# A two-layer graph network: every loop written out, gathers indexed from the resident table, and receiver rows zeroed with a quarter of the DMAs

## The chip, the cores and the metric

The kernel runs on one core of one Trainium2 chip. The number that counts is the device time of one execution in microseconds (us). It was taken three times for the kernel before the change: 5358.9, 5358.65 and 5354.03 us, so the median is 5358.65 us. One further execution was recorded instruction by instruction; it took 5373.23 us, and every row of the trace below comes from that one.

## The reference

The reference is a graph network of two layers over 12500 nodes with 64 features and 200000 edges, which come sorted by receiver (`dst`). Each layer is followed by a residual sum and a layer normalisation.

```python
# layer 0: graph attention, 4 heads of 16
h    = (x @ W_node).reshape(n, H, HD)
attn = a_src_node[src] + a_dst_node[dst] + edge_attr @ W_edge
attn = jnp.where(attn >= 0, attn, NEG_SLOPE * attn)
attn = softmax of attn over the edges of one receiver
out  = sum over the edges of a receiver of h[src] * attn,  y = layernorm(out + h)
x    = layernorm(x + y)
# layer 1: messages of a two-layer perceptron
h        = relu(concat(x[src], x[dst], edges) @ W1 + b1)
messages = h @ W2 + b2
new      = segment mean of messages over a receiver + (x @ Wn + bn)
x        = layernorm(x + new)
```

## The kernel before

The kernel is written as one program for each engine, in that engine's own order; the programs meet through semaphores (`wait_ge`, `then_inc`). The edges are padded to 128 lanes of 1568, and lane p (a partition) holds 1568 consecutive edges, so that a sum over one receiver's edges is a scan along a lane. The nodes are handled as 10 chunks (NK) of 10 nodes (NC) in each partition.

The program has five stages, one after the other. First come tables and counts (node projections, and the number of edges of each node). Then layer 0 goes over the edges in 49 turns (K0) of 32 columns (C0): GpSimd fetches the sender's row of each edge with one indirect DMA for each column of 128 edges (L472, in `gather0`), into a ring of 4 slots (`G0`). VectorE waits for a slot (L1157), makes scores, peaks and weights, multiplies (L1178) and scans (L1183), and ScalarE writes the rows out in edge order for a store by SyncE (L355). Meanwhile SyncE fills `recv_term`, the receiver rows of layer 1, with zeros (L349, two DMAs of 1 MB in each turn). A node stage follows, in which GpSimd gathers the last row of each node (L521) and scatters its new terms to each node's first edge (L526).

Layer 1 goes over the edges again, in 98 turns (K1) of 16 columns (C1). In each turn GpSimd issues 16 gathers (L562) into a ring of 4 slots (`G1`), and before it may refill a slot it waits for `relu_done` of the turn 4 before and for `ix1_ready`, which says that ScalarE has copied that turn's indices into a small buffer `ix` (L781). SyncE loads the turn's receiver rows (L407) and edge features (L410) and stores the rows of the turn before (L402). ScalarE transposes the receiver rows (L916), VectorE scans them (L1329), TensorE multiplies the edge features with W1 and adds the scanned rows by a product with the identity (both recorded at L607, the helper of every matmul, called from `edge1`), VectorE adds TensorE's result to the gathered rows in two halves (L1362), ScalarE takes the relu (L937), and VectorE and ScalarE scan and transpose the result for the store (L921). The last stage gathers each node's last row again and finishes the nodes.

```python
pool.wait_ge(ix1_ready, gather_turn)
pool.wait_ge(relu_done, free_turn)
pool.reg_add(gather_turn, gather_turn, 1)
pool.reg_add(free_turn, free_turn, 1)
gather1(slot)
```

## Time and profile before

| what | value |
|---|---|
| median of 3 executions | 5358.65 us (5354.03 to 5358.9) |
| the profiled execution | 5373.23 us, of which 5371.5 us is the span from the first to the last instruction |
| TensorE matmul busy | 1858.0 us (35%) |
| VectorE busy | 2217.9 us (41%) |
| ScalarE busy | 1736.1 us (32%) |
| GpSimd busy | 3503.4 us (65%) |
| mean granted TensorE clock | 0.610 of full speed |
| DMA | 198251 packets, 621.81 MB, mean 116 GB/s |

The profile names the engines PE (TensorE), PEld (its weight loads), DVE (VectorE), ACT (ScalarE), POOL (GpSimd) and SP (SyncE, which only issues DMAs here; SPq is its queue). The time in brackets behind an instruction is how long its engine had nothing to do just before, and what ended that: another engine's instruction, a DMA, "issue" (nothing that the trace shows) or "remote" (a signal that the trace ties to no instruction). A stage's bound is the engine that others wait for in that stage, which the share of busy time over the whole span does not tell.

### The profile page before, as it was taken

The page shows a single profiled execution, that of the slowest core. Times are in us where ns is not written, and L with a number is a line of the kernel's source. Part 1 is how long each engine was busy: PE and PEld are TensorE (multiplying, and loading weights), DVE is VectorE, ACT ScalarE, POOL GpSimd, SP SyncE. Part 2 cuts the span into 40 slices and gives each one's busy share as a digit, 9 for nine tenths or more (in the row PEclk, how much of TensorE's full clock was granted, in tenths as well). Part 3 has the DMA queues.
Part 4 walks back from the last instruction along what each step waited for, and adds up shares of the span by engine and source line. Part 5 has one row for each costly group of instructions (what it writes and reads, how often), then busy time and mean ns, then how long its engine had stood idle before and what let it go on. Part 6 is the DMA issues. An engine that isn't in the chain of part 4 may idle for free.

```text
span 5371.5 us, 22866 instructions
## 1 busy us (share of the span) xinstructions
PE 1858.0 (35%) x4147; PEld 825.9 (15%) x4147; DVE 2217.9 (41%) x2972; ACT 1736.1 (32%) x1403; POOL 3503.4 (65%) x3561
## 2 busy tenths in 40 slices
PE   4530000000000000004664455545555545545546
PEld 2210000000000000003441111111111111111126
DVE  3344222222222222225543465545555645455445
ACT  2423111111111111112223454544544545445431
POOL 5557777777777777774557566666665666666644
PEclk7865555555555555555556677767776767667665
DMA  3015333333333333332223344444444434444421
GB/s 111 7 54 188 107 105 105 105 105 105 105 105 105 105 106 105 105 102 63 89 100 105 128 155 136 156 131 153 144 137 139 158 130 151 134 145 152 133 100 54
DMA packets 198251, 621.81 MB, mean 116 GB/s; under 512 B 69963, under 2 KB 72462, under 8 KB 153808
## 3 DMA queue, kind: packets, MB, share of 16 engines
q1 hardware_dynamic: 84688, 443.79, 22.2%
q0 software_dynamic: 113280, 177.74, 14.1%
q8 instruction: 7, 0.11, 0.0%
q14 instruction: 20, 0.16, 0.0%
q10 hardware_dynamic: 256, 0.00, 0.0%
HBM read 328.11 MB, written 293.29 MB: 116 GB/s over the span
## 4 chain that ended last, share of the span: by engine, by line
POOL 29%; another core or an unknown queue 23%; issue 20%; DVE 15%; PE 10%; ACT 2%; DMA 1%; SPq 0%; DVEq 0%; ACTq 0%; POOLq 0%
POOL edge_arena L472 27%; DVE node_arena L1329 11%; PE ps L607 9%; POOL edge_arena L484 1%; ACT node_arena L800 1%; DVE edge_arena L1362 1%; DVE node_arena L1347 0%; DMA node_arena<-recv_term 0%; DMA table<-node_arena 0%; PE ps L688 0%; POOL edge_arena L562 0%; DVE node_arena L1339 0%; ACTq L936 0%; ACT L846 0%
## 5 line engine op out<-in xcount | busy, mean ns | idle before, releaser
L562 POOL DMA_INDIRECT edge_arena<-table1s,ix x1568 | 1483.9, 946 | 832.8 <-issue 507.1
L472 POOL DMA_INDIRECT edge_arena<-table,ix x1440 | 1494.0, 1037 | 501.8 <-issue 501.8
L1329 DVE TENSOR_TENSOR_SCAN node_arena<-ps,node_arena 128x510 f32<-128x510 f32 (+1 forms) x980 | 945.9, 1040 | 86.9 <-issue 62.4
L607 PE MATMUL ps<-node_arena,ident 128*128 128x512 f32 x784 | 740.4, 1101 | 327.0 <-issue 210.1
L607 PE MATMUL ps<-w1e_bd,edge_terms 128*128 128x512 f32 x784 | 507.8, 799 | 798.7 <-DVE edge_arena L1362 481.4
L607 PE MATMUL ps<-we_bd,edge_terms 128*128 128x32 f32 x392 | 93.6, 404 | 1885.9 <-issue 1468.8
L1362 DVE TENSOR_TENSOR edge_arena<-edge_arena,ps 128x1024 f32<-128x1024 f32 x196 | 238.9, 1220 | 1030.2 <-remote 854.7
L1157 DVE TENSOR_TENSOR score<-edge_arena,node_wide 128x128 f32<-128x128 f32 x49 | 18.6, 379 | 1467.5 <-DMA edge_arena<-table,ix 1451.1
L937 ACT ACTIVATE node_arena<-edge_arena 128x2048 f32<-128x2048 f32 x98 | 374.6, 3823 | 667.1 <-issue 661.2
L916 ACT ACTIVATE node_arena<-node_arena 128x2048 f32<-128x2048 f32 x98 | 375.3, 3830 | 548.7 <-DMA node_arena<-recv_term 500.3
L812 ACT ACTIVATE ps<-expo 128x128 f32<-128x128 f32 x49 | 13.8, 281 | 1403.0 <-issue 1341.9
L607 PEld LDWEIGHTS ps<-we_bd,edge_terms 128*128 128x128 f32 x392 | 87.2, 328 | 1892.3 <-issue 1551.8
L921 ACT ACTIVATE edge_arena<-node_arena 128x2048 f32<-128x2048 f32 x98 | 370.9, 3785 | 15.9 <-DVE node_arena L1329 15.9
L607 PEld LDWEIGHTS ps<-w1e_bd,edge_terms 128*128 128x128 f32 x784 | 187.4, 251 | 1180.8 <-issue 608.8
L607 PEld LDWEIGHTS ps<-node_arena,ident 128*128 128x128 f32 x784 | 198.4, 266 | 796.6 <-issue 624.2
L521 POOL DMA_INDIRECT node_arena<-rows,end_ix x200 | 189.5, 948 | 192.7 <-DMA rows<-edge_arena 73.3
L825 ACT ACTIVATE edge_arena<-node_arena 128x2048 f32<-128x2048 f32 x49 | 189.7, 3872 | 319.7 <-issue 176.3
L1183 DVE TENSOR_TENSOR_SCAN node_arena<-ps,node_arena 128x2244 f32<-128x2244 f32 x49 | 236.7, 4831 | 4.4
L607 PE MATMUL ps<-node_arena 128*128 128x512 bf16 (+1 forms) x800 | 172.6, 371 | 142.1 <-ACT node_arena L800 66.0
L1178 DVE TENSOR_TENSOR node_arena<-edge_arena,ps 128x2048 f32<-128x2048 f32 x49 | 187.8, 3833 | 0.0
L489 POOL DMA_INDIRECT dst_term<-a_dst,start_idx x100 | 105.5, 1055 | 120.8 <-DVE start_idx L1080 80.0
L800 ACT ACTIVATE node_arena<-ps,node_half 128x1057 bf16<-128x1057 f32 x100 | 114.3, 1144 | 203.7 <-remote 142.0
(200 smaller groups left out, 2109.0 us busy)
## 6 DMA issues: line engine op xcount, KB each, us to landing
recv_term<-zeros SPq DMA_DIRECT2D x98, 1024.0 KB
node_arena<-recv_term SPq DMA_DIRECT2D x98, 1024.0 KB
rows<-edge_arena SPq DMA_DIRECT2D x98, 1024.0 KB
rows<-edge_arena SPq DMA_DIRECT2D x49, 1152.0 KB
edge_arena<-table,ix POOLq DMA_INDIRECT x1568
edge_terms<-e32g_d SPq DMA_DIRECT2D x98, 256.0 KB
edge_arena<-table1s,ix POOLq DMA_INDIRECT x1568
edge_terms<-e16g_d SPq DMA_DIRECT2D x49, 256.0 KB
```

What stands on the lines that cost most here:

```text
L472: pool.indirect_dma_start(G0[slot][:, u, :], None, table0, bass.IndirectOffsetOnAxis(ap=ix[slot][:, u:u + 1], axis=0)).then_inc(gathered0[ ...
L521: pool.indirect_dma_start(RG[r][:, b, :], None, rows, bass.IndirectOffsetOnAxis(ap=end_ix[r][:, b:b + 1], axis=0)).then_inc(done[r], 16)
L562: pool.indirect_dma_start(G1[slot][:, u, :], None, table1s, bass.IndirectOffsetOnAxis(ap=ix[slot][:, u:u + 1], axis=0)).then_inc(gathered1 ...
L607: return pe.matmul(out_, lhsT, rhs, start=start, stop=stop)
L825: act.activation(heads(R0[par][:, :, 0:D]), F0_h[par][:, :, 0:HD, 1:T0], ACT.Copy)
L916: act.activation(F1_f[XF1[r]][:, :, 1:T1].rearrange("p f t -> p t f"), X1, ACT.Copy).then_inc(xf_ready, 1)
L921: act.activation(H1[r], F1_f[HF1[r]][:, :, 1:T1].rearrange("p f t -> p t f"), ACT.Copy).then_inc(rows1_ready, 1)
L937: act.activation(F1_f[HF1[r]][:, :, 1:T1].rearrange("p f t -> p t f"), G1[s], ACT.Relu).then_inc(relu_done, 1)
L1178: tt(F[:, :, 0:HD, 1:T0], G[:, :, 0:D].rearrange("p t (h d) -> p h d t", d=HD), wide(weight.unsqueeze(2), [P, H, HD, C0]), ALU.mult).then_ ...
L1183: scan(F0[par], decay, F0[par], 0.0, ALU.mult, ALU.add).then_inc(scanned0, 1)
L1329: last = scan(F[:, lo:hi], hold[:, 0:hi - lo], F[:, lo:hi], 0.0, ALU.mult, ALU.add)
L1362: tt(pre, pre, ps[:, 2 + 2 * h:4 + 2 * h, :].rearrange("p a b -> p (a b)"), ALU.add).then_inc(half_used[h], 1)
```

## The change

Every hardware loop becomes a loop of the program that writes the kernel, so that each turn's instructions stand in the code once for each turn, with constant addresses and constant numbers to wait for. The index buffers `ix`, ScalarE's copies into them and the semaphores `ix0_ready` and `ix1_ready` go; a gather reads its indices from the column of `src_idx`, the table of all sender indices, that is in SBUF all along. The zeros for `recv_term` are written by one DMA of 4 MB in every second turn of layer 0 (its source is the same 1 MB of zeros four times), and the last one by 2 MB; the waits for the zeros count 25 DMAs in place of 98. POOL's counters for its loops and the waits for `nodes_ready` inside them go as well. Matmuls, vector operations, the other DMAs and the order among them on each engine stay.

The lists of instructions as they stand in each program grow: PE from 593 to 2603, DVE from 806 to 2874, ACT from 358 to 1160, POOL from 763 to 3565 and SP from 213 to 521.

The loops not shown in the diff change in the same way as those shown (node stage, final stage, ACT, PE and DVE loops of both layers).

```diff
@@ -143,7 +143,6 @@
         carry0 = sb("carry0", [P, ROW])
         carry1 = sb("carry1", [P, D])
         lane_rows = sb("lane_rows", [P, ROW])
-        ix = [sb(f"ix{s}", [P, C0], I32) for s in range(4)]
         end_ix = [sb(f"end_ix{r}", [P, NC], I32) for r in range(2)]
         start_ix = [sb(f"start_ix{r}", [P, NC], I32) for r in range(2)]
 
...
             def chunk0(c, slot, it):
 
                 par = slot % 2
-                for z in range(2):
-                    sp.dma_start(recv_flat[:, bass.ds(c * (2 * ZERO_COLS) + z * ZERO_COLS, ZERO_COLS)],
-                                 zeros[:, :]).then_inc(recv_zeroed, 16)
+                if c % 2 == 0:
+                    n = 4 if c + 1 < K0 else 2
+                    at = c * (2 * ZERO_COLS)
+                    sp.dma_start(recv_flat[:, at:at + n * ZERO_COLS].rearrange("p (z w) -> p z w", w=ZERO_COLS),
+                                 zeros[:, :].unsqueeze(1).to_broadcast([P, n, ZERO_COLS])).then_inc(recv_zeroed, 16)
                 sp.wait_ge(edge_mm, c + 1)
                 if not (isinstance(c, int) and c + 2 >= K0):
                     sp.dma_start(edge_terms[par][:, :, :], e16g[:, bass.ds(c * 4 + 8, 4), :]).then_inc(e16_in[par], 16)
                 sp.wait_ge(rows0_ready, c + 2)
                 sp.dma_start(rows0_p[:, bass.ds(c * C0, C0), :], R0[par]).then_inc(rows0_stored[par], 16)
 
-            with sp.Fori(0, (K0 - 5) // RING0) as it:
+            for it in range(0, (K0 - 5) // RING0):
                 for slot in range(RING0):
                     chunk0(it * RING0 + slot, slot, it)
             for c in range(K0 - 5, K0):
...
                     store1(c - 1, 1 - s % 2)
 
             chunk1(0, 0, stores=False)
-            with sp.Fori(0, K1 // RING1 - 1) as it:
+            for it in range(0, K1 // RING1 - 1):
                 for i in range(RING1):
                     chunk1(it * RING1 + (i + 1), (i + 1) % RING1)
             for c in range(K1 // RING1 * RING1 - RING1 + 1, K1):
...
 
             for r in range(2):
                 pool.dma_start(scrap[:, 56 + 4 * r:60 + 4 * r], zeros[:, 0:4]).then_inc(pds_scattered[r], 16)
-            gather_turn = pool.alloc_register("gather_turn")
-            free_turn = pool.alloc_register("free_turn")
-            out_turn = pool.alloc_register("out_turn")
-
-            def gather0(slot):
+
+            def gather0(c):
                 for u in range(C0):
-                    pool.indirect_dma_start(G0[slot][:, u, :], None, table0,
-                                            bass.IndirectOffsetOnAxis(ap=ix[slot][:, u:u + 1], axis=0)).then_inc(gathered0[slot], 16)
-
+                    pool.indirect_dma_start(G0[c % RING0][:, u, :], None, table0, bass.IndirectOffsetOnAxis(
+                        ap=src_idx[:, c * C0 + u:c * C0 + u + 1], axis=0)).then_inc(gathered0[c % RING0], 16)
+
+            pool.wait_ge(src_in, 16)
             for r in range(TABS):
                 pool.wait_ge(tab_st[r], 16 * len(range(r, len(TABG), TABS)))
 
...
             pool.wait_ge(nodes_ready, 1)
             scatter_terms(0, 1)
             gather_columns(C0 + SPREAD * NK, RING0 * C0)
-            pool.reg_mov(gather_turn, RING0 + 1)
-            pool.reg_mov(free_turn, 1)
-            with pool.Fori(0, (K0 - 1) // RING0 - 1) as it:
-                for slot in range(RING0):
-                    pool.wait_ge(nodes_ready, 1)
-                    pool.wait_ge(ix0_ready, gather_turn)
-                    pool.wait_ge(g0_free, free_turn)
-                    pool.reg_add(gather_turn, gather_turn, 1)
-                    pool.reg_add(free_turn, free_turn, 1)
-                    gather0(slot)
-            pool.wait_ge(ix0_ready, K0)
-            pool.wait_ge(g0_free, K0 - 4)
-            gather0(0)
+            for c in range(RING0, K0):
+                pool.wait_ge(g0_free, c - RING0 + 1)
+                gather0(c)
 
 
             def gather_last(r, rows, RG, done):
...
             pool.wait_ge(arena_free, 1)
             pool.indirect_dma_start(lead, None, table1d,
                                     bass.IndirectOffsetOnAxis(ap=ends_i[:, 0:1], axis=0)).then_inc(lane_recv_in, 16)
-            for slot in range(RING1):
-                pool.wait_ge(ix1_ready, slot + 1)
-                gather1(slot)
-            pool.reg_mov(gather_turn, RING1 + 1)
-            pool.reg_mov(free_turn, 1)
-            with pool.Fori(0, K1 // RING1 - 1) as it:
-                for slot in range(RING1):
-                    pool.wait_ge(nodes_ready, 1)
-                    pool.wait_ge(ix1_ready, gather_turn)
-                    pool.wait_ge(relu_done, free_turn)
-                    pool.reg_add(gather_turn, gather_turn, 1)
-                    pool.reg_add(free_turn, free_turn, 1)
-                    gather1(slot)
-            for c in range(K1 // RING1 * RING1, K1):
-                pool.wait_ge(ix1_ready, c + 1)
-                pool.wait_ge(relu_done, c - RING1 + 1)
-                gather1(c % RING1)
+            for c in range(K1):
+                if c >= RING1:
+                    pool.wait_ge(relu_done, c - RING1 + 1)
+                gather1(c)
 
 
             for r in range(2):
                 pool.wait_ge(rows1_stored[r], 16 * (K1 // 2 + 1))
-            for r in range(2):
-                pool.wait_ge(end1_ix_ready, r + 1)
-                gather_last(r, rows1, RG1, rg1_in)
-            pool.reg_mov(gather_turn, 3)
-            with pool.Fori(0, NK // 2 - 1) as it:
-                for r in range(2):
-                    pool.wait_ge(nodes_ready, 1)
-                    pool.wait_ge(end1_ix_ready, gather_turn)
...
                     if g % 2:
                         last.then_inc(edge1_mm, 1)
 
-            with pe.Fori(0, K1 // RING1) as it:
+            for it in range(0, K1 // RING1):
                 for s in range(RING1):
                     edge1(it * RING1 + s, s, it)
             for c in range(K1 // RING1 * RING1, K1):
...
                         last = mm(o, carry_sel[:, b, :], carry1[:, :], False, True)
                 last.then_inc(agg_mm, 1)
 
-            with pe.Fori(0, NK // 2) as it:
+            for it in range(0, NK // 2):
                 for r in range(2):
                     node1(it * 2 + r, r, it)
 
 
         @block.scalar
         def _(act):
-            def ix_copy(slot, cols, width, ready):
-                act.activation(ix[slot][:, 0:width], src_idx[:, cols], ACT.Copy).then_inc(ready, 1)
-
             for s in range(2):
                 act.sem_inc(row_free[s], 1)
             act.sem_inc(pss_out, 2)
...
                 act.wait_ge(scanned0, c + 1)
                 act.activation(decay_h[:, :, :, 1:T0], expo[:, 1, :, :].unsqueeze(2).to_broadcast([P, H, HF, C0]),
                                ACT.Exp).then_inc(decay_ready, 1)
-                if copies:
-                    ix_copy(slot, bass.ds(c * C0 + RING0 * C0, C0), C0, ix0_ready)
                 if holds:
                     hold(c + 2, par)
                 act.wait_ge(scanned0, c + 2)
```

First place: SP in a turn of layer 0, before. `recv_term<-zeros` is the zeroing, `edge_terms<-e16g_d` the load of edge features, `rows<-edge_arena` the store; ISA rows are a wait or register work.

```order
L349 ISA
L349 DMA recv_term<-zeros 128x2048
L349 ISA
L349 DMA recv_term<-zeros 128x2048
L351 REGISTER_ALU
L353 ISA [waits edge_mm]
L353 DMA edge_terms<-e16g_d 128x512
L354 REGISTER_ALU
L355 ISA [waits rows0_ready]
L355 DMA rows<-edge_arena 128x2304
```

The same engine after the change, two turns.

```order
L348 DMA recv_term<-zeros 128x4x2048
L352 DMA edge_terms<-e16g_d 128x512 [waits edge_mm]
L354 DMA rows<-edge_arena 128x2304 [waits rows0_ready]
L352 DMA edge_terms<-e16g_d 128x512 [waits edge_mm]
L354 DMA rows<-edge_arena 128x2304 [waits rows0_ready]
```

Ten rows of one turn have become five for two turns: each wait now stands on the DMA itself, and the zeros come in one DMA ahead of the first turn of a pair.

Second place: SP in a turn of layer 1, before. `node_arena<-recv_term` loads receiver rows, `edge_terms<-e32g_d` edge features, and `rows<-edge_arena` stores the turn before.

```order
L407 ISA [waits xf_ready]
L407 DMA node_arena<-recv_term 128x2048
L409 ISA
L410 ISA [waits edge1_mm]
L410 DMA edge_terms<-e32g_d 128x512
L402 ISA [waits rows1_ready]
L402 DMA rows<-edge_arena 128x2048
L406 REGISTER_ALU
```

The same engine after the change, from the last DMA ahead of layer 1 through its first turns.

```order
L397 DMA node_arena<-recv_term 128x2048 [waits arena_free,pds_sc1,pds_sc0]
L406 DMA node_arena<-recv_term 128x2048 [waits xf_ready]
L409 DMA edge_terms<-e32g_d 128x512 [waits edge1_mm]
L406 DMA node_arena<-recv_term 128x2048 [waits xf_ready]
L409 DMA edge_terms<-e32g_d 128x512 [waits edge1_mm]
L401 DMA rows<-edge_arena 128x2048 [waits rows1_ready]
```

The order of the three DMAs is the same; the register rows between a store and the next load of receiver rows are gone.

Third place: POOL at the gathers of layer 1, before, with the loop's entry.

```order
L562 DMA edge_arena<-table1s,ix 128x128 [waits ix1_ready]
L562 DMA edge_arena<-table1s,ix 128x128 x15
L576 UNCONDITIONAL_BRANCH
L581 ISA [waits relu_done,ix1_ready,nodes_ready]
L562 DMA edge_arena<-table1s,ix 128x128 x16
```

The same place after the change, from the last scatter of the node stage.

```order
L511 DMA recv_term<-node_arena,start_ix 200704x128 x9
L540 DMA node_arena<-table1d,ends_i 128x128 [waits pds_st1,pss_st1,arena_free,pds_st0,pss_st0]
L533 DMA edge_arena<-table1s,src_idx 128x128 x64
L533 DMA edge_arena<-table1s,src_idx 128x128 [waits relu_done]
L533 DMA edge_arena<-table1s,src_idx 128x128 x15
```

The first 64 gathers (4 turns) now follow each other with no wait, and each later turn waits for `relu_done` alone.

## Rows read from the trace of the kernel before

**Rows 1.** Windows by stage: span, busy time and count per engine, clock, DMA share, GB/s.

```profile
345.00:2420.00 2075.00, 94.69 (x395) 87.92 (x395) 552.93 (x561) 344.52 (x382) 1554.46 (x1502) 0.50 0.36 111
2815.00:5166.00 2351.00, 1232.46 (x1560) 383.33 (x1560) 1228.16 (x1466) 1136.22 (x482) 1483.94 (x1569) 0.71 0.43 141
```

**Rows 2.** Groups by line: count, busy, mean ns, then idle before and what ended it.

```profile
L562 POOL DMA_INDIRECT edge_arena<-table1s,ix x1568 | 1483.9, 946 | 832.8 <-issue 507.1 <-ACT ix L781 294.7 <-ACT node_arena L937 30.9
L472 POOL DMA_INDIRECT edge_arena<-table,ix x1440 | 1494.0, 1037 | 501.8 <-issue 501.8
```

**Rows 3.** Waits of DVE in layer 0: us in total, times, longest.

```profile
DVE score L1157 <- DMA edge_arena<-table,ix: 1418.5, 43, 34.0
```

**Rows 4.** Timeline of a layer-0 turn: start, duration, instruction, idle before in brackets.

```profile
1034.49 0.95 POOL L472 DMA_INDIRECT edge_arena<-table,ix  x1 [0.30 <-issue]
1036.92 2.65 POOL L472 DMA_INDIRECT edge_arena<-table,ix  x1 [1.48 <-issue]
...
1051.06 1.79 POOL L472 DMA_INDIRECT edge_arena<-table,ix  x1 [0.30 <-issue]
...
1036.07 3.83 DVE L1178 TENSOR_TENSOR node_arena<-edge_arena,ps 128x2048 f32<-128x2048 f32 x1
...
1052.83 3.50 SPq L349 DMA_DIRECT2D recv_term<-zeros  x2
```

**Rows 5.** The last turn of layer 0, written out already before the change.

```profile
2380.22 1.94 POOL L472 DMA_INDIRECT edge_arena<-table,ix  x1 [0.36 <-issue]
...
2394.36 1.79 POOL L472 DMA_INDIRECT edge_arena<-table,ix  x1 [0.30 <-issue]
...
2393.95 1.38 SPq L349 DMA_DIRECT2D recv_term<-zeros  x2
```

**Rows 6.** POOL's timeline in layer 1, some of the gathers that it waited for.

```profile
2965.19 0.94 POOL L562 DMA_INDIRECT edge_arena<-table1s,ix  x1 [9.96 <-issue]
...
4068.89 0.94 POOL L562 DMA_INDIRECT edge_arena<-table1s,ix  x1 [11.31 <-ACT ix L781]
...
5060.50 0.95 POOL L562 DMA_INDIRECT edge_arena<-table1s,ix  x1 [4.24 <-ACT node_arena L937]
...
5091.95 0.95 POOL L562 DMA_INDIRECT edge_arena<-table1s,ix  x1 [11.74 <-ACT ix L781]
```

**Rows 7.** PE, DVE and ACT around one of these waits.

```profile
4037.07 7.60 PE L607 MATMUL ps<-node_arena,ident 128*128 128x512 f32 x8 [1.37 <-DVE node_arena L1329]
...
4061.44 1.22 DVE L1362 TENSOR_TENSOR edge_arena<-edge_arena,ps 128x1024 f32<-128x1024 f32 x1 [19.47 <-remote]
...
4064.18 3.83 ACT L937 ACTIVATE node_arena<-edge_arena 128x2048 f32<-128x2048 f32 x1 [9.15 <-issue]
4067.81 0.21 ACT L781 ACTIVATE ix<-src_idx 128x16 int32 x1
```

**Rows 8.** Waits of DVE in layer 1.

```profile
DVE edge_arena L1362 <- remote: 854.7, 80, 23.0
```

**Rows 9.** SP's stores and loads in layer 1: in the loop, then in written-out turns.

```profile
4078.58 0.35 SPq L402 DMA_DIRECT2D rows<-edge_arena  x1
4080.42 0.68 SPq L407 DMA_DIRECT2D node_arena<-recv_term  x1
...
5117.35 0.35 SPq L402 DMA_DIRECT2D rows<-edge_arena  x1
5117.74 0.43 SPq L407 DMA_DIRECT2D node_arena<-recv_term  x1
```

**Rows 10.** Waits of DVE in the counts stage.

```profile
DVE node_arena L1064 <- PE ps L607: 35.4, 38, 3.2
DVE node_arena L1064 <- issue: 7.5, 11, 1.0
```

**Rows 11.** DMA queues that bring code, over the whole span.

```profile
q8 instruction: 7, 0.11, 0.0%
q14 instruction: 20, 0.16, 0.0%
```

More of the change, by code:

```diff
@@ L383, in _ @@
             node_rows(0, 0)
-            with sp.Fori(0, NK // 2 - 2) as it:
+            for it in range(0, NK // 2 - 2):
                 for r in range(2):
@@ L715, in _ @@
             carry(1)
-            with pe.Fori(0, NK // 2 - 1) as it:
+            for it in range(0, NK // 2 - 1):
                 for r in range(2):
@@ L962, in _ @@
             turned(0, 0)
-            with act.Fori(0, NK // 2 - 1) as it:
+            for it in range(0, NK // 2 - 1):
                 for r in range(2):
@@ L1044, in _ @@
             STEPSC = 6
-            with dve.Fori(0, NK // 2) as it:
+            for it in range(0, NK // 2):
                 for r in range(2):
@@ L1406, in _ @@
             choose(0, sel1_ready)
-            with dve.Fori(0, NK // 2 - 1) as it:
+            for it in range(0, NK // 2 - 1):
                 for r in range(2):
```

83 lines of the change are left out of this document (28 added, 55 removed).

## The prediction

> **What bounds the kernel now.** I read the windows by stage first, then the groups by line and the waits, and the timelines last. Two stages hold 4426 of the 5371.5 us of the span: layer 0 with 2075 us and layer 1 with 2351 us [rows 1]. In both the reader should look at POOL, busy 1554 and 1484 us, where DVE is busy 553 and 1228.
>
> In layer 0, DVE waits 1418.5 us for gathers [rows 3], and POOL waits for nobody: all idle time of its gathers is "issue" [rows 2]. A plain gather is 0.95 us with 0.30 idle before it [rows 4], so 32 make 32 x 1.25 = 40.0 us a turn. The group gives (1494.0 + 501.8) / 45 = 44.35 us [rows 2]. The timeline shows where the other 4.35 go: the gather that meets DVE's L1178 takes 2.65 with 1.48 idle, 2.88 more than a plain one, the next ones are a little long too, and one near SP's DMAs takes 1.79, 0.84 more [rows 4]. The register work of POOL's loop has no share, since the ordinary gap of 0.30 stands at every gather.
>
> In layer 1, POOL's floor is 98 x 16 x 1.25 = 1960 us, and the stage takes 2351. POOL's gathers there have 832.8 us of idle time [rows 2]. Of it 1568 x 0.30 = 470.4 is the ordinary gap, so 362.4 us are stops. In the timeline, 23 stops are over 8 us: from the first with 9.96 to the last with 11.74 [rows 6] they hold 280.6 us, or 273.7 without the ordinary gaps. What is left, 362.4 - 273.7 = 88.7 us, are short stops such as the one of 4.24 [rows 6].
>
> A long stop looks like this. PE's last products for a turn, begun at 4037.07, last 7.60 and so end at 4044.67, yet DVE's add that needs them begins at 4061.44, after a wait of 19.47 for a "remote" signal [rows 7]. POOL had stopped issuing at 4068.89 - 11.31 = 4057.58 [rows 6]. So PE's signal came 16.8 us after PE was done, and 3.9 us after POOL had fallen silent. All such waits of L1362 hold 854.7 us, 80 times [rows 8]. I read it so: while POOL issues without pause, PE's signals arrive late; the ring runs full, POOL stops, the signals come, and the next cycle begins. POOL's stop is then paid for by the signals, not by the loops.
>
> **The change part by part.** The sum is made against the profiled execution, 5373.23 us (1.73 around its span), 14.6 us or 0.27% above the median of 5358.65.
>
> *Loops of layer 0, written out: 0.* SP's, DVE's, ACT's and PE's register work lies beside POOL's issue, and if that cover went, POOL's floor would still be 40.0 a turn. The last turn is written out already, and it has the same two long gathers, 1.94 and 1.79 [rows 5]. SP's part is bounded by 0.84 x 49 = 41 us either way: gone, or doubled by the larger DMA. I take 0, as the written-out turn shows.
>
> *Zeros by a quarter of the DMAs: 0.* SP spends 3.50 us on two in a loop turn and 1.38 in the written-out one [rows 4, 5]. Nobody waits behind SP there, since DVE waits for gathers. The bytes are the same 100 MB. A burst of 4 MB may delay gathers on their way, but POOL does not wait for their landing and its ring is 4 turns deep, 4 x 44.35 = 177 us; only a burst in the last turn would show. This is inside the 41 us above.
>
> *ScalarE's index copies gone: 0.* A gather waits for the copy by name, but the relu ahead of it begins at 4064.18 and lasts 3.83, so it ends at 4068.01, and the copy begins at 4067.81 and ends at 4068.02 [rows 7]. The relu is next in line and ends at the same moment. The bound is 23 long stops by the copy's 0.21, 5 us.
>
> *SP's register work in layer 1: -44.* From the store of rows to the next load of receiver rows SP takes 4080.42 - 4078.58 = 1.84 us in the loop and 5117.74 - 5117.35 = 0.39 in the written-out turns [rows 9]. The 1.45 us saved lie on the path load, transpose, scan, product, add, relu. Over 98 turns that is 142 us, but only stops that POOL makes can be won, and in a long stop PE's late signal is what ends last, so nothing is won there. That leaves the short stops, 88.7 us at most and nothing at least. Some of them are refills of a ring that was just emptied by a long stop, which a shorter path does not touch, so I take the middle, 44.
>
> *PE's, DVE's and ACT's loops in layer 1: 0.* The matmuls, their waits and their signals are as many as before, and so are the gathers that hold the signals up. The long stops stay. From below, all 273.7 us could go; from above, rival C.
>
> *Counts stage: -7.* In the counts DVE waits 7.5 us for "issue", which is what a loop's registers look like, and 35.4 for PE [rows 10]. I take 7, between 0 and 43.
>
> *Node and final stages, POOL's counters: 0.* Their gathers are issued in the same way, and the gap at each is the ordinary one.
>
> *More code.* The lists grow from 593 + 806 + 358 + 763 + 213 = 2733 to 10723 instructions. The code of before came in 27 packets [rows 11]; by the same proportion, it would be 106. The nearest price for a gather held up is the 2.88 us of rows 4. POOL has 2802 of the 7990 added instructions, so 28 of the 79 added packets: between 0 and 28 x 2.88 = 81 us. I take 0, because both layers' code is read in one direction by engines that spend about 1 us on an instruction.
>
> The 27 packets also say that a loop, once loaded, was not loaded again on each of its passes, of which layer 1 alone has 24 on each engine [rows 11]. The Trainium skill ("Runtime: NRT & Kernel Launch", section "Instruction fetch mechanics") says that code is streamed ahead in order, mostly hidden, and that a taken branch to a page not held makes an engine wait, for which reason kernels prefer unrolling. By its first half more code costs 0 and not 81; by its second half these loops would have paid at each pass, which the 27 packets don't bear out, so no gain is entered for it.
>
> The sum is -44 - 7 = -51: 5373.23 - 51 = 5322 for an execution like the profiled one, and 5358.65 - 51 = 5307 beside the median.
>
> **The rivals.**
>
> A. Nothing moves. SP's time is won, but a short stop saved only brings the next long one forward: POOL then waits the 362.4 us all the same. For it speaks that PE's signals decide; against it, that some short stops end with the relu and no late signal [rows 6]. Only the counts' 7 us remain: 5352.
>
> B. The long stops shrink. If PE's signals are late because other engines' register work fills the same path, taking that work away helps them. For it: SP's own time between two DMAs falls by 1.45. Against it: POOL's gathers, which the silence at 4057.58 points to, stay. All would give 5307 - 274 = 5033; half, 5170, which I take.
>
> C. Slower. A short stop is today a pause in which signals get through. If the quicker path removes it, POOL issues for longer without pause, and the signals are held for longer. The wait of L1362 is 854.7 / 80 = 10.7 us in the mean and 23.0 at the longest [rows 8]. If in half of the 23 cycles it becomes the longest, that costs 11.5 x 12.3 = 141 us: 5307 + 141 = 5448. It decides as soon as POOL's runs between stops grow by more than a turn's 20 us.
>
> D. Slower by code that arrives late at POOL, as bounded above: 5307 + 81 = 5388.
>
> **How the numbers follow.** The forecast has a chance of 0.48, A 0.17, B 0.13, C 0.14 and D 0.08. The forecast's own range is from 5358.65 - 89 - 43 = 5227 to 5359. The range over the cases goes from 5190 (near half of B) to 5425 (all of D, the smaller half of C). About 0.2% (11 us) is what a measurement of this kernel can tell from no change. Faster by more than that: B and nearly all of the forecast, 0.59. Within it: A and the small end of the forecast, 0.19. Slower: C and D, 0.22.
>
> **What would show it.** In the profile of the changed kernel L472's group should again make about 44 us a turn, and layer 0 about 2075. SP's step from store to load in layer 1 should be about 0.4. POOL's idle time in layer 1 should be near 790, with L1362's "remote" still above 700 and some 23 stops over 8 us; their releaser should read L937, since the copy is gone. A layer 0 below 2030 or above 2120 would refute the first zero; a "remote" far below 700, or stops that vanish, would be B; more idle time at L1362 than now would be C; gaps of POOL near instruction packets would be D.

## The result and the profile after

The changed kernel takes 5339.03 us in the median of 17 executions (5314.75 to 5358.81), against 5358.9 us for the kernel before in the same number (5344.19 to 5382.39). The ratio is 0.9963, with a 95% interval of 0.9950 to 0.9975: about 20 us faster, where 51 were forecast. In two groups of the experiments below the same kernel gave 0.9939 (0.9925 to 0.9953) and 0.9955 (0.9935 to 0.9976), 28 and 26 us.

First the page of the changed kernel: two groups of POOL's gathers (layer 1 at L533, layer 0 at L468), DVE's add (L1298), and the queues that bring code.

```profile
L533 POOL DMA_INDIRECT edge_arena<-table1s,src_idx x1568 | 1480.8, 944 | 812.0 <-issue 469.3
L468 POOL DMA_INDIRECT edge_arena<-table,src_idx x1440 | 1501.8, 1043 | 495.8 <-issue 495.8
L1298 DVE TENSOR_TENSOR edge_arena<-edge_arena,ps 128x1024 f32<-128x1024 f32 x196 | 238.6, 1218 | 1037.1 <-remote 892.8
q8 instruction: 33, 0.54, 0.0%
q14 instruction: 75, 0.61, 0.0%
```

Beside [rows 2], layer 0's gathers make (1501.8 + 495.8) / 45 = 44.39 us a turn, where they made 44.35. POOL's idle time in layer 1 went from 832.8 to 812.0. DVE waits as long for PE's signals as before, 892.8 us against the 854.7 of [rows 8]. Four times as much code came in, in 108 packets for the 27 of [rows 11].

The next rows are one long stop in the changed kernel, to be set beside [rows 6, 7]: PE, DVE, ACT, SP and POOL around the same gather of POOL.

```profile
4024.20 7.50 PE L558 MATMUL ps<-node_arena,ident 128*128 128x512 f32 x8 [1.39 <-DVE node_arena L1265]
4047.95 1.22 DVE L1298 TENSOR_TENSOR edge_arena<-edge_arena,ps 128x1024 f32<-128x1024 f32 x1 [18.86 <-remote]
4050.01 1.22 DVE L1298 TENSOR_TENSOR edge_arena<-edge_arena,ps 128x1024 f32<-128x1024 f32 x1 [0.84 <-remote]
4051.32 3.83 ACT L875 ACTIVATE node_arena<-edge_arena 128x2048 f32<-128x2048 f32 x1 [16.82 <-issue]
4050.01 0.33 SPq L409 DMA_DIRECT2D edge_terms<-e32g_d  x1
4050.39 0.43 SPq L401 DMA_DIRECT2D rows<-edge_arena  x1
4050.86 0.43 SPq L406 DMA_DIRECT2D node_arena<-recv_term  x1
4055.41 0.94 POOL L533 DMA_INDIRECT edge_arena<-table1s,src_idx  x1 [12.60 <-ACT node_arena L875]
```

By its record PE is done at 4024.20 + 7.50 = 4031.70, POOL falls silent at 4055.41 - 12.60 = 4042.81, and DVE gets PE's signal at 4047.95: the stop is as it was. Two things in it are new or were overlooked. The gather starts 0.26 us after the relu's end (4051.32 + 3.83 = 4055.15); before it was 4068.89 - 4068.01 = 0.88. The same holds over the stage: 0.27 us in 41 of the 42 turns that POOL stopped for, and 0.88 in 37 of 39 before. And SP's three DMAs follow each other at the moment when the late signal arrives: SP itself had been waiting for it, at the load of edge features (L409). That load waits for PE's signal alone, and DVE's second add for nothing else either, so it is PE's signal that is late and not the landing of the gathers.

Not every late signal waits for POOL to stop, though. Of DVE's 78 waits that make the 892.8 us, 42 (476 us) end while POOL goes on issuing; of the 80 in the kernel before, 38 (411 of 854.7 us).

The stages, measured from one gather of POOL to another: the node stage from the end of layer 0's last gather to layer 1's first, layer 1 from there to the first gather of the last stage, and the last stage from there to the end. "Late" is DVE's idle time before its add that reads "remote". The kernels with names of their own are told of below. Each row is one profiled execution, the ratio is that of the timed ones.

| kernel | ratio to before | node stage | layer 1 | last stage | late |
|---|---|---|---|---|---|
| before | 1 | 395.1 | 2368.0 | 188.1 | 855 |
| before_again | (one execution) | 412.5 | 2345.3 | 191.1 | 814 |
| changed | 0.9963 | 395.4 | 2345.1 | 179.9 | 893 |
| after_again | 0.9939 | 395.9 | 2372.2 | 178.0 | 888 |
| after_third | 0.9955 | 396.6 | 2352.8 | 179.8 | 821 |
| sp_loop | 0.9934 | 395.3 | 2342.3 | 177.1 | 874 |
| sp_only | 1.0024 | 416.1 | 2385.8 | 190.6 | 877 |
| l1_loops | 0.9956 | 396.7 | 2366.9 | 177.9 | 883 |
| ix_back | 0.9995 | 395.7 | 2388.3 | 177.3 | 909 |
| copy_dead | 0.9905 | 395.8 | 2320.4 | 177.7 | 822 |
| ix_only | 1.0004 | 411.8 | 2354.1 | 195.1 | 858 |
| node_loops | 0.9982 | 411.5 | 2330.2 | 183.9 | 836 |
| node_only | 0.9966 | 396.3 | 2384.0 | 180.4 | 855 |
| zeros_back | 0.9937 | 396.1 | 2335.8 | 179.3 | 791 |

Layer 1 differs by 27 us between three executions of the changed kernel. A difference of 20 us there cannot be read from one pair of profiles; the ratios, each from 5 to 23 executions, have to carry it. The changed kernel itself was timed on the chip of sp_loop, sp_only, ix_back, ix_only and zeros_back (after_again) and on that of l1_loops (after_third), but not beside node_loops, copy_dead and node_only; what these are compared with is its ratio from other groups.

### The profile page after: what moved, and what is told of

Same layout as the page of the kernel before. It is cut to its first block, busy times and chain, and to the rows that moved or that the text cites. A ratio compares the mean times of both kernels' runs of the same rounds, so it can differ in the third digit from the quotient of the medians.

```text
span 5337.3 us, 18081 instructions
## 1 busy us (share of the span) xinstructions
PE 1853.8 (35%) x4131; PEld 818.9 (15%) x4147; DVE 2214.3 (41%) x2972; ACT 1727.7 (32%) x1256; POOL 3508.4 (66%) x3561
## 4 chain that ended last, share of the span: by engine, by line
POOL 30%; another core or an unknown queue 22%; issue 18%; DVE 14%; PE 11%; ACT 3%; ACTq 1%; DMA 1%; SPq 0%; DVEq 0%; POOLq 0%
POOL edge_arena L468 28%; PE ps L558 11%; DVE node_arena L1265 10%; DVE edge_arena L1298 2%; POOL edge_arena L479 1%; ACTq L874 1%; ACT node_arena L745 1%; ACT node_arena L875 1%; POOL dst_term L484 0%; DVE node_arena L1283 0%; ACT edge_arena L859 0%; DMA table<-node_arena 0%; POOL edge_arena L533 0%; DVE carry_sel L1147 0%
## 5 line engine op out<-in xcount | busy, mean ns | idle before, releaser
L533 POOL DMA_INDIRECT edge_arena<-table1s,src_idx x1568 | 1480.8, 944 | 812.0 <-issue 469.3
L468 POOL DMA_INDIRECT edge_arena<-table,src_idx x1440 | 1501.8, 1043 | 495.8 <-issue 495.8
L1298 DVE TENSOR_TENSOR edge_arena<-edge_arena,ps 128x1024 f32<-128x1024 f32 x196 | 238.6, 1218 | 1037.1 <-remote 892.8
L768 ACT ACTIVATE edge_arena<-node_arena 128x2048 f32<-128x2048 f32 x49 | 189.7, 3871 | 323.6 <-DVE node_arena L1119 230.8
L511 POOL DMA_INDIRECT recv_term<-node_arena,start_ix x100 | 97.5, 975 | 118.7 <-ACT node_wide L814 91.2
```

The source lines that it names most:

```text
L468: pool.indirect_dma_start(G0[c % RING0][:, u, :], None, table0, bass.IndirectOffsetOnAxis(ap=src_idx[:, c * C0 + u:c * C0 + u + 1], axis=0 ...
L533: pool.indirect_dma_start(G1[c % RING1][:, u, :], None, table1s, bass.IndirectOffsetOnAxis(ap=src_idx[:, c * C1 + u:c * C1 + u + 1], axis= ...
L768: act.activation(heads(R0[par][:, :, 0:D]), F0_h[par][:, :, 0:HD, 1:T0], ACT.Copy)
L1298: tt(pre, pre, ps[:, 2 + 2 * h:4 + 2 * h, :].rearrange("p a b -> p (a b)"), ALU.add).then_inc(half_used[h], 1)
```

## The experiments

Two theories stood against each other at first. Theory S is the forecast's: SyncE's register work in layer 1 was on the path. Theory H is the other half of the forecast's own reading: PE's signals, held while POOL issues, set the time of layer 1 and hide the rest. Each ratio is to the kernel before, on the same chip; all edits are to the changed kernel unless the text says "before".

### SyncE's loop: put back, and taken out alone

```diff
# sp_loop, in the changed kernel (sp_only does the reverse in the kernel before)
-            for it in range(0, K1 // RING1 - 1):
+            with sp.Fori(0, K1 // RING1 - 1) as it:
                 for i in range(RING1):
                     chunk1(it * RING1 + (i + 1), (i + 1) % RING1)
```

> The changed kernel with SyncE's loop over the turns of layer 1 put back, all else as changed. Theory S (the gain of about 20 us is SyncE's register work in layer 1): the ratio to the kernel before goes back to about 1.000, and POOL's stops in layer 1 grow by 20 us or more. Rival H (what decides layer 1 is PE's signals, held while POOL issues, and SyncE's time is hidden behind them): the ratio stays near the changed kernel's 0.996, although the step from SyncE's store to its load is 1.8 us again in place of 0.4.

Measured 0.9934 (0.9921 to 0.9947); the changed kernel gave 0.9939 on the same chip.

> The kernel before with one part of the change: SyncE's loop over the turns of layer 1 written out, all else as before. Theory S, the forecast's own term: 44 us less, a ratio of 0.992. Theory I (SyncE's time is hidden behind PE's late signals): the ratio is 0.999 to 1.001, with the step from store to load at 0.4 us all the same.

Measured 1.0024 (1.0009 to 1.0038). Written out, SyncE's loop wins nothing, and theory S falls. Rows of the kernel before show why. The first is SP's wait in layer 1 (us in total, times, longest), then come SP's DMAs at the long stop of [rows 7].

```profile
SPq L410 <- remote: 893.2, 41, 31.5
...
4063.03 0.33 SPq L410 DMA_DIRECT2D edge_terms<-e32g_d  x1
4063.56 0.35 SPq L402 DMA_DIRECT2D rows<-edge_arena  x1
4064.22 0.33 SPq L407 DMA_DIRECT2D node_arena<-recv_term  x1
```

Where POOL stops, the step from store to load was 4064.22 - 4063.56 = 0.66 us already; over the stage it was 0.60 us in the median of the 22 that fall into a long stop, and 3.53 in the 69 outside of any stop. The 1.84 of [rows 9] is from a quick turn, in which POOL does not stop. ScalarE does wait for SP there, and its transposes wait for these loads for less in the changed kernel, 301 us in place of 500. But the load stands behind L410, which waits for PE's late signal. The 95 steps fall from 263 to 40 us in all, and SP waits for more than that at the same place in the changed kernel:

```profile
SPq L409 <- remote: 1344.5, 42, 43.5
```

### The loops of layer 1 on all four engines

l1_loops makes the same edit on SP, PE, ACT and DVE at once (`chunk1`, `edge1`, `turn1`, `turn1`).

> The changed kernel with the loops of layer 1 put back on SyncE, TensorE, ScalarE and VectorE; the copies stay gone, and GpSimd's gathers, the node stage and the last stage stay written out. Theory I (layer 1's gain is the copies): the ratio is that of the changed kernel, 0.994 to 0.996. Rival L (the written-out loops of layer 1 are needed for the gain): 0.998 to 1.001.

Measured 0.9956 (0.9940 to 0.9971), with 0.9955 for the changed kernel in the same group (after_third). The loops of layer 1 on these four engines are worth nothing that can be measured.

> The changed kernel beside them: 0.993 to 0.998, with a node stage of 395 us and a last stage of 177 to 182.

> The changed kernel once more, beside the others of this group on one chip. Its ratio was 0.9963 (0.9950 to 0.9975), so between 0.993 and 0.998 is expected.

Both came out within that.

### The index copies

```diff
# ix_back (layer 1 shown; layer 0 in the same way)
+                pool.wait_ge(ix1_ready, c + 1)
                 for u in range(C1):
-                        ap=src_idx[:, c * C1 + u:c * C1 + u + 1], axis=0))
+                        ap=ix[c % RING1][:, u:u + 1], axis=0))
...
                 act.activation(..., G1[s], ACT.Relu).then_inc(relu_done, 1)
+                if c + RING1 < K1:
+                    ix_copy(s, slice((c + RING1) * C1, ...), C1, ix1_ready)
# copy_dead: the same, without the wait and the new index operand in layer 1
```

> The changed kernel with ScalarE's index copies put back in both layers, so that each turn's gathers wait for the copy and read their indices from the small buffer. If the copies cost nothing, as forecast, the ratio stays near 0.996. If the first gather of a turn was held by them (0.2 us in some 40 stops, and more by a copy that comes late), the ratio goes up by 0.002 or more.

Measured 0.9995 (0.9984 to 1.0007), with 0.9934 and 0.9937 for sp_loop and zeros_back in the same group and 0.9939 for the changed kernel on this chip: putting the copies back takes the gain away, some 0.6%. ACT's relu and copy and POOL's next two gathers in ix_back:

```profile
4045.13 3.83 ACT L891 ACTIVATE node_arena<-edge_arena 128x2048 f32<-128x2048 f32 x1 [19.95 <-issue]
4048.76 0.21 ACT L738 ACTIVATE ix<-src_idx 128x16 int32<-128x16 int32 x1
...
4049.72 0.94 POOL L539 DMA_INDIRECT edge_arena<-table1s,ix  x1 [15.38 <-ACT ix L738]
4052.15 0.94 POOL L539 DMA_INDIRECT edge_arena<-table1s,ix  x1 [1.48 <-issue]
```

Relu and copy end at 4048.96 and 4048.97, as the forecast said of the kernel before, and yet the gather starts 0.76 us after the relu, against 0.26 in the changed kernel. What the forecast compared were the recorded ends; the gather is held for longer than they say. Also, the second gather after a stop has a gap of 1.48 in place of 0.30 in some turns: 8 times in the kernel before, 7 in ix_back, once in the changed kernel. By the kernel before: 39 stops x (0.88 - 0.26) = 24 us, and 7 x 1.2 = 8 us of gaps, 32 in all; by the 25 stops of ix_back itself it is 25 x 0.50 + 7 x 1.2 = 21 us. The table agrees in the mean: layer 1 takes 2374 us in its five rows whose gathers wait for copies, and 2347 in the nine others.

> The changed kernel with ScalarE's index copies made again in both layers; in layer 1 no gather waits for them or reads them. If what the copies cost is the wait for their signal (0.5 to 0.6 us later than the relu's, at each of some 40 stops), the ratio is that of the changed kernel, 0.994 to 0.996. If it is ScalarE's time or the small buffer's writing, the ratio is the 0.9995 of the kernel in which gathers wait for the copies.

Measured 0.9905 (0.9873 to 0.9938). The copies of layer 1 are made and cost nothing, if no gather waits for them or reads them. So not ScalarE's time but the wait or the reading of a buffer just written is what costs; these two were not parted. Whether this kernel is even faster than the changed one is not shown: its interval meets that of after_again (0.9925 to 0.9953), which is from another group and chip.

```diff
# ix_only, in the kernel before
-            with pool.Fori(0, K1 // RING1 - 1) as it:
...
-                    pool.wait_ge(ix1_ready, gather_turn)
-                    pool.wait_ge(relu_done, free_turn)
...
+            for c in range(K1):
+                if c >= RING1:
+                    pool.wait_ge(relu_done, c - RING1 + 1)
+                gather1(c)
...
-                    ix_copy(s, bass.ds(c * C1 + RING1 * C1, C1), C1, ix1_ready)
```

> The kernel before with one part of the change: in layer 1 the gathers take their indices from the resident table and ScalarE's copies are gone, with GpSimd's gathers of that stage written out; every other loop, layer 0 and the zeroing stay. Theory I (the gain is the index copy: in the kernel before a stopped gather starts 0.88 us after the relu's end, in the changed one 0.27): the 39 stops x 0.61 us are 24 us, so the ratio is that of the changed kernel, 0.994 to 0.996, and the relu-to-gather step is 0.27 us. Theory L (the gain is the other engines' written-out loops): the ratio is 0.999 to 1.001.

Measured 1.0004 (0.9990 to 1.0019): a miss for theory I. The relu-to-gather step is 0.27 us there, as expected, and layer 1 took 2354.1 us, but the kernel as a whole is no faster. So the copies cost some 0.6% where all else is written out, and nothing measurable where all else is in loops (both on one chip). What takes the gain back in the second case was not found; the profiled execution, of 5375.59 us where the median of the twelve is 5389.56, need not show it.

### The loops of the node stage and of the last stage

```diff
# node_loops, in the changed kernel: on SP, PE, ACT and DVE (one of eight shown)
-            for it in range(0, NK // 2 - 2):
+            with dve.Fori(0, NK // 2 - 2) as it:
                 for r in range(2):
                     node0(it * 2 + (r + 1), 1 - r, it + r, it + 1)
# node_only, in the kernel before: the reverse, with POOL's loops written out as well
```

> The kernel before, profiled once more, to see how much its stages vary from one execution to the next. Theory N (its node stage, with loops, takes 395 us in one execution and 412 to 416 in others, so loops cost time there): the node stage, from the last gather of layer 0 to the first of layer 1, takes 395 to 416 us and the last stage 188 to 195. Theory I (the gain lies in layer 1's index copies): layer 1 takes 2365 to 2390 us against 2336 to 2372 in the kernels without copies. Both can hold.

It took 5356.84 us, with a node stage of 412.5 us and a last stage of 191.1, as theory N has it; its layer 1 took 2345.3, less than theory I asked.

> The changed kernel with the loops of the node stage and of the last stage put back on SyncE, TensorE, ScalarE and VectorE; both edge stages, the gathers and the zeroing stay as changed. Theory N: the last stage goes from 178 to 190 us and the node stage from 395 to between 395 and 412, so the ratio goes up by 0.002 to 0.005 against the changed kernel's 0.994 to 0.996. Rival, the forecast's own reading (loops cost nothing in these two stages): the ratio stays.

Measured 0.9982 (0.9958 to 1.0005), with a node stage of 411.5 and a last stage of 183.9. The node stage is longer, as theory N has it, but the ratio parts nothing: its interval holds both 1 and values of the changed kernel.

> The kernel before with one part of the change: all loops of the node stage and of the last stage written out, on all five engines; both edge stages, the index copies and the zeroing as before. Theory N (the loops of these two stages cost about 17 and 12 us): the node stage takes 395 us, the last stage 177 to 183, and the ratio is 0.994 to 0.997. Rival (their worth is noise between executions): 0.999 to 1.001.

Measured 0.9966 (0.9944 to 0.9988). So these loops, forecast at nothing, are worth about 0.3% in the kernel before, some 18 us. ix_back has them written out too, with the same short stages, and gains nothing (0.9995), so what these loops are worth does not carry over from one kernel to the next. POOL's stop before a chunk's scatters, and before a gather of the last stage, in before_again:

```profile
2588.92 1.00 POOL L526 DMA_INDIRECT recv_term<-node_arena,start_ix  x1 [12.07 <-issue]
...
5225.45 0.94 POOL L521 DMA_INDIRECT node_arena<-rows,end_ix  x1 [4.42 <-ACT end_ix L959]
```

The same two places in the changed kernel:

```profile
2595.30 1.00 POOL L511 DMA_INDIRECT recv_term<-node_arena,start_ix  x1 [9.10 <-ACT node_wide L814]
...
5216.39 0.94 POOL L506 DMA_INDIRECT node_arena<-rows,end_ix  x1 [3.09 <-ACT end_ix L895]
```

Here POOL's burst is short (10 gathers and 10 scatters of a chunk), and POOL waits for the other engines' chain of one chunk. The stops shown are longer by 3 us for a chunk and by 1.3 in the last stage; that the loops' register work on that chain makes the difference is inferred from the edits, and no row shows it. The first profile of the kernel before showed 9.2 at this stop and a node stage of 395.1; four of five profiles with loops show 411 to 416, and all fifteen without them 394 to 397. The forecast had looked at the one execution in five that had none of it. In node_loops POOL's own loops stay written out and the node stage is as long as with all of them (411.5), so it is not POOL's loop. Which of the other four it is was not parted.

### The zeroing

zeros_back writes two DMAs of 1 MB in every turn again, as the minus lines of the change's diff.

> The changed kernel with the receiver rows zeroed by two DMAs of 1 MB in every turn again. If the zeroing is hidden behind POOL, as forecast, layer 0 stays at about 44.4 us a turn and the ratio near 0.996. If larger DMAs hold gathers up (rival), layer 0 gets faster by some us a turn pair and the ratio falls below 0.994; if fewer DMAs had won time, it goes up towards 1.000.

Measured 0.9937 (0.9914 to 0.9960), with 44.4 us a turn in layer 0: hidden, as forecast.

### PE's late signals

```diff
# half_gathers                                   # and DVE waits for half as many
-                for u in range(C1):
+                for u in range(0, C1, 2):
# pause_land, after each turn's gathers
+                pool.wait_ge(gathered1[c % RING1], (c // RING1) * (16 * C1) + 16 * C1)
# pause_turn, after each turn's gathers
+                pool.memset(zeros[:, :], 0.0).then_inc(paused, 1)
+                pool.wait_ge(paused, c + 1)
# land_24 (land_32 with 32), after each gather
+                    if (c * C1 + u + 1) % 24 == 0:
+                        pool.wait_ge(gathered1[c % RING1], (c // RING1) * (16 * C1) + 16 * (u + 1))
# land_24_fill, behind that wait
+                        pool.memset(zeros[:, :], 0.0).then_inc(paused, 1)
+                        pool.wait_ge(paused, (c * C1 + u + 1) // 24)
```

> The changed kernel with only every second gather of layer 1 issued (the other half of the rows is left out), so POOL issues for 10 us a turn and not 20. Theory H (PE's signals arrive late only while POOL issues without pause): DVE's add waits on PE's signals by far less than the 893 us of the changed kernel, below 200, and the stage falls from 2345 us to 98 x 15 = 1470. Rival (the signals are late because PE itself or its queue is slow): the waits stay above 500 us and the stage above 1900.

One execution took 4502.48 us, and layer 1 took 1513.3. DVE's waits in that stage:

```profile
DVE edge_arena L1298 <- PE ps L558: 89.2, 56, 4.0
...
DVE edge_arena L1298 <- remote: 18.8, 2, 9.6
```

With POOL issuing for 10 us of a turn, PE's signals are prompt, as theory H has it, and a turn takes 1513.3 / 98 = 15.4 us. But half of the gathered bytes are gone as well. pause_land keeps them:

> The changed kernel with a pause of POOL after each turn's gathers of layer 1 in which it does nothing: it waits until the rows of that turn have landed, 2 us or more. The pause in which it filled a tile gave 0.9889, but left DVE's wait for PE's signals at 790 us. Theory H1 (filling a tile holds the signals too, so an idle pause lets more of them through): the remote wait falls below 500 us and the ratio below 0.985. Theory H2 (a pause of about 2 us is too short, whatever POOL does in it): the remote wait stays above 700 us and the ratio lies between 0.986 and 1.000.

Layer 1 took 2483.7 us, 25.3 a turn. Its six timed executions lay between 5309 and 5469 us, too far apart for a ratio, and the profiled one is the longest of them; what the shortest looks like no trace shows. DVE's add and POOL's gathers in its profile, and four rows of one turn:

```profile
L1299 DVE TENSOR_TENSOR edge_arena<-edge_arena,ps 128x1024 f32<-128x1024 f32 x196 | 230.4, 1217 | 1242.6 <-DMA edge_arena<-table1s,src_idx 1242.6
L533 POOL DMA_INDIRECT edge_arena<-table1s,src_idx x1568 | 1479.5, 944 | 983.0 <-DMA edge_arena<-table1s,src_idx 533.5 <-issue 449.5
...
4013.87 0.94 POOL L533 DMA_INDIRECT edge_arena<-table1s,src_idx  x1 [5.70 <-DMA edge_arena<-table1s,src_idx]
4021.35 7.42 PE L559 MATMUL ps<-node_arena,ident 128*128 128x512 f32 x8
4028.80 0.33 SPq L409 DMA_DIRECT2D edge_terms<-e32g_d  x1
4028.84 0.94 POOL L533 DMA_INDIRECT edge_arena<-table1s,src_idx  x1 [0.30 <-issue]
```

There is no "remote" left at all: DVE waits for gathers alone, and POOL pauses 533.5 / 98 = 5.4 us a turn. DVE's wait for gathers could hide a late signal, but SP's load, which waits for PE's signal alone, shows that there is none: PE is done at 4021.35 + 7.42 = 4028.77, and the load starts 0.03 us later, although POOL has been issuing since 4013.87. It is 0.03 us in all 94 turns that have this wait. In the changed kernel it is up to 30.9 us, 886 in all. So it is POOL's issuing without a long enough pause, not the number of gathers or bytes, that holds PE's signals. In five of the six executions the pause costs more than it gives (5416 us and more). Theory H1 holds for the wait and not for the ratio, and as the pause was not 2 us long, the run does not tell an idle pause from a longer one. The other kernels look for a shorter one.

> The changed kernel with a pause of GpSimd after the gathers of each turn of layer 1: it fills a tile that is not used any more with zeros, 1.8 us, and waits for that. Theory H (PE's signals are held while POOL issues, and a pause lets them through): the long stops go, a turn takes 20.0 + 2.2 = 22.2 us in place of 23.9, and the stage falls by up to 160 us: a ratio of 0.966. Rival (a pause of 2 us is too short to let signals through): the stops stay and the pauses are added in part, so the stage grows by up to 98 x 2.2 = 216 us, less what the stops give back: a ratio of 0.995 to 1.03.

Measured 0.9889 (0.9869 to 0.9910), with a layer 1 of 2326.2 us and 790.3 us still late. It is faster than the changed kernel (0.9939 on this chip), less than theory H said: the stops over 8 us got fewer, 11 for 20, and did not go.

> The changed kernel with GpSimd waiting after every 32nd gather of layer 1 (two turns) until that gather has landed, which took 5.3 us where it was done in every turn and left no late signal of PE. Theory H (the signals are held by issuing that lasts; a pause of 5 us in 40 lets them through): no long stops, two turns in 40 + 5.3 us, a stage of 98 x 22.7 = 2220 us in place of 2345, a ratio near 0.972. Rival (40 us of issuing are too long): some stops stay, the stage takes 2300 to 2400 us and the ratio is 0.985 to 1.005.

Measured 0.9984 (0.9970 to 0.9998), with a layer 1 of 2364.3 us and 828.2 us late. The pause was not the expected 5.3 us but about 2 (1.77 and 2.24 in two places); after 40 us of issuing it lets nothing through, and only adds.

> The same pause after every 24th gather. Theory H: no long stops, 30 + 5.3 us for a turn and a half, 98 x 23.5 = 2306 us, a ratio of 0.985 to 0.988. If the pause after 32 gathers is too late, this one is the faster of the two.

Measured 0.9872 (0.9850 to 0.9893), with a layer 1 of 2317.2 us and 694.2 us late, so the stops got fewer (14 over 8 us) and did not go. The pause was about 2 us here too. The ratio is as expected, but not by the expected mechanism.

> The changed kernel with GpSimd pausing after every 24th gather of layer 1 until it has landed and then filling an unused tile, some 2.1 + 2.2 = 4.3 us in place of 2.1. Theory H (a pause of 4 us in 34 lets PE's signals through): the late signals fall below 300 us, a turn takes 16 / 24 x 34.3 = 22.9 us and the stage about 2250, a ratio of 0.975. Rival (the late signals need more than that, and the pauses are added to the stops): the remote wait stays above 500 us and the ratio is 0.985 to 1.000.

Measured 0.9772 (0.9735 to 0.9809): 5265.58 us, 2.3% faster than the kernel before, and the best of all. Layer 1 took 2237.5 us. One pause in POOL's timeline, and DVE's add in layer 1:

```profile
3998.34 1.81 POOL L538 MEMSET zeros<- 128x2048 f32 x1 [1.55 <-DMA edge_arena<-table1s,src_idx]
4000.42 0.95 POOL L534 DMA_INDIRECT edge_arena<-table1s,src_idx  x1 [0.27 <-POOL zeros L538]
...
L1303 DVE TENSOR_TENSOR edge_arena<-edge_arena,ps 128x1024 f32<-128x1024 f32 x196 | 234.0, 1218 | 966.6 <-DMA edge_arena<-table1s,src_idx 561.2 <-remote 283.3 <-issue 104.8
```

A pause of 1.55 + 1.81 + 0.27 = 3.6 us after 30 us of issuing brings the late signals from 821 to 893 down to 283 us, as theory H has it; POOL fills a tile in half of this pause, so filling does not hold the signals. Most of DVE's wait is now for gathers: the stage is near POOL's own pace.

## Why the prediction was right or wrong

**Right.** The direction, by luck, as it came from other terms than the one that carried it; and the time lies in the range of 5190 to 5425. Layer 0 stayed at 44.4 us a turn, the zeroing is hidden, and the extra code cost nothing: 108 packets (106 were forecast) and no longer gap at POOL's gathers. On that, the Trainium skill ("Runtime: NRT & Kernel Launch", section "Instruction fetch mechanics") has code streamed ahead and mostly hidden, and the trace agrees. Its other half, that a loop pays at a taken branch to code not held, was dismissed on the count of packets; layer 1 bears the dismissal out (l1_loops, 0.9956 against 0.9955). In the node and last stages loops do cost, but no run here shows that it is the fetch that they pay for.

The reading that POOL's issuing holds PE's signals was right too, and stronger than the forecast used it: the pauses show it. The cycle that the forecast drew from it, in which the signals come when POOL stops, holds for about half of them: 38 of the 80 waits in the kernel before end while POOL issues.

**Wrong: "SP's register work in layer 1: -44".** It is 0 (sp_loop, sp_only, l1_loops). The forecast took the price, 1.45 us, from a quick turn, and its cover, the short stops, from other turns. At the long stops the step was about 0.6 us, SP's load stood behind SP's own wait for PE's signal, and the short stops did not shrink: the 88.7 us that the forecast set for them are 110.8 in the changed kernel (812.0 of idle time, less 1568 x 0.30 of ordinary gaps, less 230.8 of the 20 stops that are over 8 us). The forecast had the rival that says this, A, and gave it 0.17.

**Wrong: "ScalarE's index copies gone: 0".** Put back into the changed kernel, they cost some 0.6%, by 0.5 to 0.6 us in each stop and the gaps behind it. The forecast compared the ends of two rows, 4068.01 and 4068.02, and took the gather to be free as the rows end. The row of the waiting gather stood beside them: 4068.89, 0.87 us after both [rows 6]. No gather of that trace waits for the relu alone, so how much of the 0.87 was the copy's could not be read from it; the bound should then have been 39 x 0.87 = 34 us, and not 5.

**Wrong: "Node and final stages, POOL's counters: 0".** They give about 0.3% in the kernel before (node_only, 0.1 to 0.6%), some 18 us. The forecast looked at the gaps between POOL's gathers and not at POOL's stops in these stages. In the changed kernel the chunk's stops end with ScalarE's work (`node_wide`), and in four of five profiles with loops POOL waits longer there; which part of the chain is longer no row shows. It is not POOL's counters, which node_loops leaves out.

**Not to be seen: "Counts stage: -7".** Layer 0's main gathers begin at 424.7 us in the first profile of before and at 409.9 in the second, and at 419.6 and 415.5 in the changed kernel. In all profiles it is 409.4 to 424.7 us with the loops of that stage (five) and 406.6 to 419.8 without (fifteen): more spread than effect.

**The sum.** Two terms set at 0 gave what there was, and the term that carried the forecast gave nothing. The single parts do not add up cleanly: 0.3% for the two stages alone and nothing for the copies alone, against 0.4 to 0.6% for the whole change. That taking the copies out wins something measurable only when the rest is written out is shown; why is open.

## What to carry to other kernels

Take the price of a wait from a turn in which somebody waits, and look first at what the step itself stands behind: a saving ahead of a held signal is only waited for again. Read what a wait costs at the row that waits, not at the recorded end of the work: a helper that ends "at the same moment" as the real one can still cost, though here dropping it paid only together with the rest. Where an engine issues indirect DMAs without pause and others wait for "remote", try a deliberate pause: here 3.6 us after each 24 gathers was worth more than everything in the change.

## What the runs showed of the hardware that was not expected

While POOL issues indirect DMAs for long, many of PE's signals arrive late. In the changed kernel DVE waits 10 us in the median for one that comes while POOL issues; where POOL comes to a long stop, the signal comes 3 to 6.5 us after its last gather. Pauses of about 2 us change little, whether every 40 us (828 us late), 30 us (694) or 20 us (790), 3.6 us every 30 us much (283), and 5.4 us every 20 us remove it all. By SP's loads, which wait for PE's signal alone, it is the same: 886 us behind PE's end in the changed kernel, 886, 849 and 816 with the three short pauses, 323 with 3.6 us and 3 with 5.4. So among these runs it is the length of the pause that counts, more than how often it comes. Which path is blocked no run here shows.

A gather that waits for a second signal, of a copy that ends with the first, and reads what that copy wrote, starts 0.5 to 0.6 us later.

With loops of a few passes, six of the ten stops of a chunk in the node stage are 2 to 3 us longer in the second profile of the kernel before than in the changed kernel; in the first profile, of the same program, they are not.
